# A selective scan on one core: one softplus pass on another engine, and three pieces of TensorE work at other steps

## The chip, the cores and the metric

The kernel runs on one core of a Trainium2 chip. The metric is the device time of one launch in microseconds (us), lower is better. A core has five engines that run their own instruction streams: PE (TensorE, matrix products), DVE (VectorE), ACT (ScalarE), POOL (GpSimd) and SP (SyncE, which here only issues DMAs). Each engine works its stream in order, and they meet at semaphores.

## The reference

Four layers on x of shape 4 x 96 x 64 x 64. Layers 0 and 1 contain a selective scan over four directions (rows, columns, and both reversed), layers 2 and 3 are attention with a feed-forward part. The change lies in the scan alone, which computes for every direction, channel (192) and state (16):

```python
delta = jax.nn.softplus(jnp.einsum('bkrl,kdr->bkdl', dt, dtproj_w) + dtproj_b)
def step(h, t):
    u_t, d_t, b_t, c_t = t
    h = jnp.exp(d_t[..., None] * A) * h + (d_t * u_t)[..., None] * b_t[:, :, None, :]
    return h, jnp.sum(h * c_t, -1)          # one y per channel and time
...
y = y_forward + y_reversed                  # summed over the directions
```

## The kernel before

`scan_phase` runs once per scan layer. Its work is cut into units: one unit is one batch item, one direction and 1024 time steps, for 192 channels and 16 states. Layer 0 (L = 4096) has 64 units, layer 1 (L = 1024) has 16. Half of the units, 40, are of the reverse direction (`d = 1`): in layer 0 four forward units are followed by four reverse ones, in layer 1 they alternate. A reverse unit adds the forward result to its own, so it loads forward y back from DRAM.

A unit has 24 steps (`STEPS`): 8 pairs of states by 3 groups of 64 channels. `place(i)` gives pair and group. One step i, numbered s over all units, is:

- PE: `fill_b` fills one half of the two-slot PSUM tile `ps_b` for step s+2, as soon as scan s is done (eight transposes), then `add_y` adds the product of step s-5 into `ps_y`.
- DVE: in steps 2, 4, 7, 9, 12, 14, 17, 19 and 22 a multiply of the slot by B (L632), then the scan itself (L640).
- ACT: the exponential dA for step s+4 (L485), and three or four pieces of the outer product of delta*u and B (L531).
- POOL: the product of h and C, hc (L682), and every other step a copy of the carried state (L676). It starts an even step when the scan after it is done.
- SP: loads of C, B, delta and the rest, in an order written out by hand in `turn`.

Beside this each unit prepares delta, delta*u and B for a unit to come. These pieces run through one PSUM tile, `ps_x`, which PE fills and ACT drains: semaphores `aux_filled` and `aux_drained`, 11 fills per unit (`AUX`). Tuples name the step in which PE issues each: `B_AT` (turn_b), `DUT_AT` (four turn_du), `DELTA_AT` (three step_sum, the sum of the three parts of delta), `X_AT` (three step_product, whose drain soft_in makes relu and abs). ACT drains a fill one step after PE made it. Softplus is computed on whole 128 x 1536 tiles in steps `SOFT_AT`: e = exp(-|x|) (`ex`), lnx = 1 + e, low = lnx - 1, ln(lnx); POOL then makes low = e - low (L655, `make_low`, step `LOW_AT`), the part that rounding lost. `make_du` (L660) runs at step 18.

Forward y: SP stores y of the unit before, later issues `load_yfwd` into the same tile `ysb` (L242), two DMAs on one semaphore. PE waits for both at step `YFWD_AT` and adds all three groups.

Of the kernel before, what the change touches and what calls it, by code (L numbers as in the profile page):

```python
# [15 lines left out]
DG = D // QD  # L16
# [13 lines left out]
OUT_LEAD = 8  # L30
B_AT = 0
DUT_AT = (1, 3, 6, 8)
DELTA_AT = (11, 13, 16)
X_AT = (18, 20, 22)
YFWD_AT = 21
Y_AT = (2, 3, 5)
SOFT_AT = (0, 3, 6, 8)
LOW_AT, DU_AT = 6, 18
AUX = 11
# [10 lines left out]
def scan_phase(nc, tag, L, dram):  # L50
# [3 lines left out]
    BC = NCH == 4  # L54
    NBLK = CH // P
    PACK = CH + MM
    OUTS = NBLK * QN
    AUX0 = 20
    PREP0 = 4
    with ExitStack() as ctx:  # L60
# [87 lines left out]
        with nc.Block() as block:  # L148
            @block.sync
            def _(sp):  # L150
# [93 lines left out]
                def turn(U, i, d, before, now, after, second, third):  # L244

                    q, od, t0 = after
                    at = U * AUX + AUX0

                    def products(step):
                        sp.wait_ge(prod_done, U * STEPS + (step + 1 + HRING))  # L250

                    def multiplied(pair):
                        sp.wait_ge(mul_done, U * (MUL_PAIRS * DG) + (pair - SP_PAIRS + 1) * DG)

                    sp.wait_ge(aux_drained, at)
                    load_dt(*third)
                    products(3)
                    load_c(2, *now)
                    sp.wait_ge(y_evacuated, U * 3 + 3)
                    store_y(*before)  # L260
                    products(7)
                    load_c(3, *now)
                    multiplied(5)
                    load_b(7, i, *now)
                    products(8)
                    load_c(7, *now)
                    sp.wait_ge(delta_stored, U * 48 + 96)
                    for g in range(DG):
                        load_drep(g, 1 - i)
                    load_rates(od, 1 - i)  # L270
                    sp.wait_ge(aux_drained, at + 5)
                    load_xc(second[0], second[2])
                    load_b16(second[1], second[2])
                    if d:
                        sp.wait_ge(y_stored, U * 32 + 48)
                        load_yfwd(*now)
                    products(13)
                    load_c(0, q, t0)
                    products(14)
                    load_c(4, *now)  # L280
                    multiplied(6)
                    load_b(5, 1 - i, q, t0)
                    sp.wait_ge(aux_drained, at + 8)
                    store_delta(i)
                    products(18)
                    load_c(5, q, t0)
                    products(22)
                    load_c(1, q, t0)
                    products(23)
                    load_c(6, q, t0)  # L290
                    multiplied(7)
                    load_b(6, 1 - i, q, t0)
# [47 lines left out]
            def _(pe):  # L340
# [18 lines left out]

                def add_yfwd(reverse):  # L360

                    pe.wait_ge(yfwd_loaded, reverse * 32 + 32)
                    for g in range(DG):
                        pe.matmul(ps_y[:, g, :], ident[:, :], ysb[:, g, :], start=False, stop=False, skip_group_check=True)

# [7 lines left out]
                def step_sum(W, k):  # L373

                    part = slice(k * MM, (k + 1) * MM)
                    if k == 0:
                        pe.wait_ge(soft_act, W * 4 + 4)
                        wait_alone(pe, prep_step, W * 2 + 1, mark)
                    pe.matmul(ps_x[:, :], ident[:, :], lnx[:, part], start=True, stop=False)
                    pe.matmul(ps_x[:, :], ident[:, :], low[:, part], start=False, stop=False)  # L380
                    pe.matmul(ps_x[:, :], ident[:, :], rl[:, part], start=False, stop=True).then_inc(aux_filled, 1)
# [32 lines left out]
                turn_b()  # L414
                pe.wait_ge(prep_step, 2)
                for j in range(4):
# [4 lines left out]
                for W in (1, 2):  # L421
                    pe.wait_ge(dt_loaded, 96 * (W + 1))
                    for k in range(3):
                        pe.wait_ge(aux_drained, 5 + 6 * W + k)
                        step_product(k)
                    if W == 1:
                        for k in range(3):
                            pe.wait_ge(aux_drained, 14 + k)
                            step_sum(1, k)

                def unit(U, V, d, parity, c):
                    at = U * AUX + AUX0
                    for i in range(STEPS):
# [12 lines left out]
                        if i == B_AT:  # L446
                            pe.wait_ge(b16_loaded, U * 16 + 32)
                            wait_alone(pe, aux_drained, at, mark)
                            turn_b()
                        if i in DUT_AT:  # L450
                            k = DUT_AT.index(i)
                            if k == 0:
                                pe.wait_ge(prep_step, U * 2 + PREP0)
                            pe.wait_ge(aux_drained, at + (1 + k))
                            turn_du(k)
                        if i in DELTA_AT:
                            k = DELTA_AT.index(i)
                            pe.wait_ge(aux_drained, at + (5 + k))
                            step_sum(U + 2, k)
                        if i in X_AT:  # L460
                            k = X_AT.index(i)
                            if k == 0:
                                pe.wait_ge(dt_loaded, U * 96 + 384)
                            pe.wait_ge(aux_drained, at + (8 + k))
                            step_product(k)
                        if d and i == YFWD_AT:
                            add_yfwd(V + c if BC else V)

# [5 lines left out]
            def _(act):  # L474
# [19 lines left out]
                def soft_step(k, at, W, freed=None):  # L494
                    done = W * 4
                    if k == 0:
# [5 lines left out]
                    elif k == 1:  # L502
                        act.wait_ge(soft_act, done + 1)
                        act.activation(lnx[:, :], ex[:, :], ACT.Identity, bias=1.0).then_inc(soft_act, 1)
                    elif k == 2:
                        act.wait_ge(soft_act, done + 2)
                        act.activation(low[:, :], lnx[:, :], ACT.Identity, bias=-1.0).then_inc(soft_act, 1)  # L507
                    else:
                        act.activation(lnx[:, :], lnx[:, :], ACT.Ln).then_inc(soft_act, 1)

# [35 lines left out]
                for k in range(3):  # L546
                    soft_in(0, k)
                for k in range(4):
                    soft_step(k, 0, 0)
# [11 lines left out]
                for W in (1, 2):  # L561
                    act.wait_ge(prep_step, 2 * W - 1)
                    act.wait_ge(dt_loaded, 96 * (W + 1))
                    for k in range(3):
                        soft_in(5 + 6 * W, k)
                    if W == 1:
                        for k in range(4):
                            soft_step(k, 11, 1, (2, 48))
                        for k in range(3):
                            drain_delta(14, k)  # L570

                def unit(U, V, d, parity, c):
                    at = U * AUX + AUX0
                    for i in range(STEPS):
# [7 lines left out]
                        if i in Y_AT:  # L582
# [3 lines left out]
                            drain_y(k, U * STEPS + (LAST[k] + 1 + YLAG + DG - STEPS))  # L586
                        if i == B_AT + 1:
                            drain_b(at + 1, 1 - parity)
                        if i - 1 in DUT_AT:
                            drain_du(at + 2, DUT_AT.index(i - 1), 1 - parity)  # L590
                        if i - 1 in DELTA_AT:
                            drain_delta(at + 5, DELTA_AT.index(i - 1))
                        if i - 1 in X_AT:
                            k = X_AT.index(i - 1)
                            if k == 0:
                                act.wait_ge(dt_loaded, U * 96 + 384)
                            soft_in(at + 8, k)
                        n0 = (i + OUT_LEAD) * (SP_PAIRS * OUTS) // STEPS
                        n1 = (i + 1 + OUT_LEAD) * (SP_PAIRS * OUTS) // STEPS
                        while n0 < n1:  # L600
# [4 lines left out]
                            if p == SP_PAIRS and k0 == 0:  # L605
                                act.wait_ge(aux_drained, at + 5)
                            outer_part(p % SP_PAIRS, parity if p < SP_PAIRS else 1 - parity, k0, k1)
                            n0 = n0 + k1 - k0
                        if i in SOFT_AT:
                            soft_step(SOFT_AT.index(i), U * AUX + (AUX0 - 3), U + 2, (U * 2 + PREP0, U * 48 + 96))  # L610

# [35 lines left out]
            def _(pool):  # L647
# [4 lines left out]
                def make_low(W):  # L652

                    pool.wait_ge(soft_act, W * 4 + 3)
                    pool.tensor_tensor(low[:, :], ex[:, :], low[:, :], ALU.subtract).then_inc(prep_step, 1)  # L655
# [11 lines left out]
                def unit(U, V, d, parity, c):  # L667
                    for i in range(STEPS):
# [16 lines left out]
                        if i == DU_AT:  # L685
                            make_du(U + 2, U * AUX + (AUX0 + 8))

# [1656 lines left out]
```

## Time and profile before

| | us |
|---|---|
| median of 3 runs | 9286.04 (9282.37 to 9294.07) |
| the profiled execution, its own time | 9289.41 |
| its span, first to last instruction | 9287.9 |
| layer 0, first to last scan | 1002.4 to 5496.0 |
| layer 1, first to last scan | 6640.5 to 7797.2 |

Times of instructions come from the one profiled execution. Times in views are counted from the start of the span.

### The profile page before, as it was taken

The page shows a single profiled execution, that of the slowest core. Times are in us where ns is not written, and L with a number is a line of the kernel's source. Part 1 is how long each engine was busy: PE and PEld are TensorE (multiplying, and loading weights), DVE is VectorE, ACT ScalarE, POOL GpSimd, SP SyncE. Part 2 cuts the span into 40 slices and gives each one's busy share as a digit, 9 for nine tenths or more (in the row PEclk, how much of TensorE's full clock was granted, in tenths as well). Part 3 has the DMA queues.
Part 4 walks back from the last instruction along what each step waited for, and adds up shares of the span by engine and source line. Part 5 has one row for each costly group of instructions (what it writes and reads, how often), then busy time and mean ns, then how long its engine had stood idle before and what let it go on. Part 6 is the DMA issues. An engine that isn't in the chain of part 4 may idle for free. (4 is left out here: it accounts for less than half of the span.)

```text
span 9287.9 us, 125207 instructions
## 1 busy us (share of the span) xinstructions
PE 8112.6 (87%) x33788; PEld 3688.5 (40%) x33788; DVE 7674.7 (83%) x6133; ACT 6519.7 (70%) x11656; POOL 5482.7 (59%) x3094
## 2 busy tenths in 40 slices
PE   8997699999999999999999977788699997877777
PEld 2332344444444444444444432233244443222222
DVE  7887599999999999999999978767399997986545
ACT  2221699999999999999999975111499997012444
POOL 1322599999999999999999960000398995000000
PEclk9999899999999999999999989899799998887777
DMA  1232456655655656656565679110355655110000
GB/s 49 79 80 76 103 145 149 148 147 144 150 149 140 155 144 147 152 144 151 147 149 144 149 169 232 37 46 18 84 144 143 150 148 142 32 48 18 14 16 19
DMA packets 377954, 1046.04 MB, mean 113 GB/s; under 512 B 90652, under 2 KB 93884, under 8 KB 372746
## 3 DMA queue, kind: packets, MB, share of 16 engines
q1 hardware_dynamic: 367884, 977.54, 42.5%
q0 software_dynamic: 8672, 58.64, 2.4%
q10 hardware_dynamic: 896, 4.72, 0.2%
q14 instruction: 378, 3.10, 0.1%
q8 instruction: 124, 2.03, 0.1%
HBM read 815.13 MB, written 225.53 MB: 112 GB/s over the span
## 5 line engine op out<-in xcount | busy, mean ns | idle before, releaser
L682 POOL TENSOR_TENSOR scan_hc<-scan_h,scan_crep 128x1024 f32<-128x1024 f32 x1920 | 4515.3, 2374 | 107.4 <-DVE scan_h L640 93.1
L640 DVE TENSOR_TENSOR_SCAN scan_h<-scan_dA,scan_carry,scan_ps_b 128x1024 f32<-128x1024 f32 x1536 | 3517.8, 2334 | 247.9 <-PE scan_ps_b L348 110.1
L531 ACT ACTIVATE scan_outer<-scan_duT,scan_bT 128x192 f32<-128x192 f32 x6452 | 2459.5, 465 | 0.1
L485 ACT ACTIVATE scan_dA<-scan_drep,scan_rates 128x1024 f32<-128x1024 f32 x1928 | 2236.0, 1160 | 56.3 <-DVE scan_h L640 44.6
L356 PE MATMUL scan_ps_y<-scan_hc,scan_sel 128*64 128x512 f32 x7720 | 2103.0, 624 | 0.0
L348 PEld LDWEIGHTS scan_ps_b<-scan_ident,scan_outer 128*128 128x128 f32 x9632 | 1055.9, 142 | 837.8 <-issue 430.8
L348 PE MATMUL scan_ps_b<-scan_ident,scan_outer 128*128 128x128 f32 x9632 | 1323.6, 281 | 65.1 <-DVE scan_h L640 42.6
L632 DVE TENSOR_TENSOR scan_ps_b<-scan_ps_b,scan_brep 128x1024 f32<-128x1024 f32 x720 | 875.1, 1215 | 203.8 <-PE scan_ps_b L348 202.5
L640 DVE TENSOR_TENSOR_SCAN scan_h<-scan_dA,scan_ps_b 128x1024 f32<-128x1024 f32 x384 | 858.0, 2274 | 101.9 <-PE scan_ps_b L348 96.5
L973 POOL COPY front_xct<-front_xcn 96x512 f32 (+1 forms) x80 | 228.0, 2921 | 1134.5 <-ACT front_xcn L1105 1134.5
L348 PEld LDWEIGHTS scan_ps_b<-scan_ident,scan_duT 128*128 128x128 f32 x5760 | 638.8, 142 | 479.2 <-DVE scan_h L640 255.5
L348 PE MATMUL scan_ps_b<-scan_ident,scan_duT 128*128 128x128 f32 x5760 | 789.0, 281 | 42.1 <-DVE scan_h L640 36.9
L1201 DVE SCALAR_TENSOR_TENSOR front_conv<-front_hp,front_dw,front_conv 96x512 f32<-96x512 f32 x992 | 662.1, 738 | 0.0
L1038 PE MATMUL front_ps<-front_hp,front_w 96*96 (+1 forms) x1440 | 634.2, 597 | 8.2 <-DVE front_hp L1149 8.2
L356 PEld LDWEIGHTS scan_ps_y<-scan_hc,scan_sel 128*64 128x64 f32 x7720 | 384.6, 135 | 328.6 <-issue 313.7
L1019 PE MATMUL front_ps<-front_xp,front_diag 96*96 96x512 f32 x864 | 414.0, 640 | 45.3 <-DVE front_xp L1160 45.3
L1105 ACT ACTIVATE front_xcn<-front_ps,front_cb 96x512 f32<-96x512 f32 x80 | 54.6, 683 | 546.2 <-PE front_ps L1038 546.2
L1173 DVE SCALAR_TENSOR_TENSOR front_band<-front_xp,front_dec,front_band 96x1024 f32<-96x1024 f32 (+1 forms) x420 | 428.3, 1097 | 4.3 <-ACT front_hp L1092 4.3
L1533 DVE SCALAR_TENSOR_TENSOR back_rout<-back_pad,back_rec,back_rout 96x1024 f32<-96x1024 f32 (+1 forms) x420 | 428.0, 1097 | 0.0
L655 POOL TENSOR_TENSOR scan_low<-scan_ex,scan_low 128x1536 f32<-128x1536 f32 x84 | 290.4, 3457 | 205.0 <-ACT scan_low L507 205.0
L1423 PE MATMUL back_ps<-back_pad,back_diag 96*96 96x512 f32 x864 | 384.2, 608 | 18.2 <-ACT back_pad L1466 18.2
L1038 PEld LDWEIGHTS front_ps<-front_hp,front_w 96*96 96x96 f32 x1440 | 233.1, 162 | 403.5 <-issue 403.5
(224 smaller groups left out, 8323.9 us busy)
## 6 DMA issues: line engine op xcount, KB each, us to landing
scan_crep<-scratch_c SPq DMA_DIRECT2D x1296, 256.0 KB, 4.3
scan_drep<-scratch_delta SPq DMA_DIRECT2D x492, 256.0 KB, 7.8
scan_brep<-scratch_b SPq DMA_DIRECT2D x488, 256.0 KB, 5.2
scratch_y<-scan_ysb SPq DMA_DIRECT2D x164, 384.0 KB, 4.4
scan_xu<-scratch_xc SPq DMA_DIRECT2D x84, 512.0 KB, 8.9
scratch_delta<-scan_ex SPq DMA_DIRECT2D x84, 512.0 KB, 5.6
scan_ysb<-scratch_y SPq DMA_DIRECT2D x80, 384.0 KB, 10.7
scan_xu<-scratch_xc SPq DMA_DIRECT2D x168, 128.0 KB, 9.2
```

The source lines that it names most:

```text
L348: last = pe.transpose(ps_b[:, i % 2, blk * P:(blk + 1) * P], src.rearrange("p n d -> p (n d)"), ident[:, :])
L356: last = pe.matmul(ps_y[k * QD:(k + 1) * QD, g, :], sel[:, :], hc[:, i % CRING, k * MM:(k + 1) * MM], start=(pair == 0), stop=(i in LAST), ...
L485: act.activation(dA[:, i % ARING, :], drep[parity][g][:, :], ACT.Exp, scale=rates[parity][:, col:col + 1]).then_inc(exp_done, 1)
L531: last = act.activation(outer[(parity + p) % 2][:, blk, :, n, :], duT[parity][:, blk, :, 0, :], ACT.Copy, scale=bT[parity][:, blk, col:col ...
L632: dve.tensor_tensor(ps_b[:, i % 2, :], ps_b[:, i % 2, :], brep[m % 2][:, :], ALU.mult).then_inc(mul_done, 1)
L640: dve.tensor_tensor_scan(h[:, i % HRING, step], dA[:, i % ARING, step], ps_b[:, i % 2, step], start, ALU.mult, ALU.add).then_inc(scan_done, 1)
L682: pool.tensor_tensor(hc[:, i % CRING, :], h[:, i % HRING, :], crep[slot(pair)][:, :], ALU.mult).then_inc(prod_done, 1)
L1019: last = pe.matmul(ps[0:C, bank, :], diag[:, s, t, :], taps(xpv, t // 6, t % 6, 16 * k, 16), start=(t == 0), stop=(t == 35))
L1038: last = pe.matmul(ps[0:C, h, :], w3[:, t, h * C:(h + 1) * C], hpv[:, ds(j * RJ + (HALO - 1 + t // 3), RJ), HALO - 1 + t % 3:HALO - 1 + t ...
L1173: dve.scalar_tensor_tensor(out=out, in0=src, scalar=dec[:, s, t:t + 1], in1=out, op0=ALU.mult, op1=ALU.add).then_inc(band_step, 1)
L1201: dve.scalar_tensor_tensor(out=out, in0=src, scalar=wt, in1=out, op0=ALU.mult, op1=ALU.add).then_inc(conv_step, 1)
L1533: dve.scalar_tensor_tensor(out=out, in0=src, scalar=rec[:, s, t:t + 1], in1=out, op0=ALU.mult, op1=ALU.add).then_inc(rec_step, 1)
```

## The change

The pass low = lnx - 1 goes from ACT to POOL, ahead of POOL's e - low, and `LOW_AT` goes from step 6 to 4; ACT's ln waits for it and moves from step 8 to 7. The second pass stays at step 3. `turn_b` goes from step 0 to step 23 of the unit before, behind the three step products; its ACT drain goes from step 1 to step 0. The third step product goes from step 22 to 21. The three groups of forward y are added at steps 15, 19 and 22 instead of all at 21; the wait for the load stands before the first. The remaining edits renumber semaphore counts; the SP queue's order is as it was.

```diff
-B_AT = 0
+B_AT = 23
 DUT_AT = (1, 3, 6, 8)
 DELTA_AT = (11, 13, 16)
-X_AT = (18, 20, 22)
-YFWD_AT = 21
+X_AT = (18, 20, 21)
+YFWD_AT = (15, 19, 22)
 Y_AT = (2, 3, 5)
-SOFT_AT = (0, 3, 6, 8)
-LOW_AT, DU_AT = 6, 18
+SOFT_AT = (0, 3, 7)
+LOW_AT, DU_AT = 4, 18
...
-    AUX0 = 20
-    PREP0 = 4
+    AUX0 = 21
+    PREP0 = 6
...
-                def add_yfwd(reverse):
-                    pe.wait_ge(yfwd_loaded, reverse * 32 + 32)
-                    for g in range(DG):
-                        pe.matmul(ps_y[:, g, :], ident[:, :], ysb[:, g, :], start=False, stop=False, skip_group_check=True)
+                def add_yfwd(reverse, g):
+                    if g == 0:
+                        pe.wait_ge(yfwd_loaded, reverse * 32 + 32)
+                    pe.matmul(ps_y[:, g, :], ident[:, :], ysb[:, g, :], start=False, stop=False, skip_group_check=True)
...
+                pe.wait_ge(b16_loaded, 32)
+                pe.wait_ge(aux_drained, 20)
+                turn_b()
...
                         if i == B_AT:
-                            pe.wait_ge(b16_loaded, U * 16 + 32)
-                            wait_alone(pe, aux_drained, at, mark)
+                            pe.wait_ge(b16_loaded, U * 16 + 48)
+                            wait_alone(pe, aux_drained, at + 10, mark)
                             turn_b()
...
-                        if d and i == YFWD_AT:
-                            add_yfwd(V + c if BC else V)
+                        if d and i in YFWD_AT:
+                            add_yfwd(V + c if BC else V, YFWD_AT.index(i))
...
-                    elif k == 2:
-                        act.wait_ge(soft_act, done + 2)
-                        act.activation(low[:, :], lnx[:, :], ACT.Identity, bias=-1.0).then_inc(soft_act, 1)
                     else:
+                        act.wait_ge(prep_step, W * 3 + 1)
                         act.activation(lnx[:, :], lnx[:, :], ACT.Ln).then_inc(soft_act, 1)
...
-                        if i == B_AT + 1:
-                            drain_b(at + 1, 1 - parity)
+                        if i == (B_AT + 1) % STEPS:
+                            drain_b(at, 1 - parity)
...
-                    pool.wait_ge(soft_act, W * 4 + 3)
+                    wait_alone(pool, soft_act, W * 3 + 2, mark)
+                    pool.tensor_scalar(low[:, :], lnx[:, :], 1.0, None, ALU.subtract).then_inc(prep_step, 1)
+                    pool.wait_ge(prep_step, W * 3 + 1)
                     pool.tensor_tensor(low[:, :], ex[:, :], low[:, :], ALU.subtract).then_inc(prep_step, 1)
```

## Rows read from the trace of the kernel before

**Rows 1.** The page: busy time, and the granted clock in 40 slices.

```profile
PE 8112.6 (87%) x33788; PEld 3688.5 (40%) x33788; DVE 7674.7 (83%) x6133; ACT 6519.7 (70%) x11656; POOL 5482.7 (59%) x3094
...
PEclk9999899999999999999999989899799998887777
```

**Rows 2.** Busy time by stretch: length, then each engine's busy us (count), clock, DMA.

```profile
2000.00:2500.00 500.00, 475.72 (x2429) 237.28 (x2428) 470.24 (x237) 488.03 (x900) 462.74 (x273) 0.99 0.60 147
```

**Rows 3.** Lines, whole run (durations), then 1500:4500 (busy us, mean ns, idle before).

```profile
L640 DVE TENSOR_TENSOR_SCAN scan_h<-scan_dA,scan_carry,scan_ps_b x1536: 2318/2323/2350, 1002.4 to 5496.0; 128x1024 f32<-128x1024 f32 x192
...
L507 ACT ACTIVATE scan_low<-scan_lnx 128x1536 f32<-128x1536 f32 x43 | 64.5, 1501 | 0.0
...
L655 POOL TENSOR_TENSOR scan_low<-scan_ex,scan_low 128x1536 f32<-128x1536 f32 x43 | 148.8, 3460 | 42.9 <-ACT scan_low L507 42.9
```

**Rows 4.** Waits, 1500:4500: who waited for whom, us in total, times, longest.

```profile
DVE scan_h L640 <- PE scan_ps_b L348: 76.7, 93, 1.0
...
DVE scan_ps_b L632 <- PE scan_ps_b L348: 52.0, 110, 1.6
...
POOL scan_carry L676 <- DVE scan_h L640: 177.5, 156, 2.0
...
PE scan_ps_x L394 <- ACT scan_bT L518: 49.8, 43, 1.4
```

**Rows 5.** Load of forward y: SyncE timeline, these two landings, median of 44.

```profile
3032.67 1.49 SPq L242 DMA_DIRECT2D scan_ysb<-scratch_y  x2
...
DMA to landing us min/median/max: 9.6/10.1/10.5
...
scan_ysb<-scratch_y SPq DMA_DIRECT2D x44, 384.0 KB, 10.6
```

**Rows 6.** TensorE in one reverse unit: start us, us, line, tile, count.

```profile
3035.27 1.09 PE L348 MATMUL scan_ps_b<-scan_ident,scan_duT 128*128 128x128 f32 x8
...
3037.30 1.09 PE L348 MATMUL scan_ps_b<-scan_ident,scan_outer 128*128 128x128 f32 x8
...
3039.33 1.13 PE L379 MATMUL scan_ps_x<-scan_lnx,scan_ident 128*128 128x512 f32 x2
...
3054.22 2.84 PE L364 MATMUL scan_ps_y<-scan_ysb,scan_ident 128*128 128x512 f32 x6
```

**Rows 7.** VectorE in the same unit, same columns.

```profile
2999.53 1.23 DVE L632 TENSOR_TENSOR scan_ps_b<-scan_ps_b,scan_brep 128x1024 f32<-128x1024 f32 x1 [0.68 <-PE scan_ps_b L348]
...
3034.47 2.35 DVE L640 TENSOR_TENSOR_SCAN scan_h<-scan_dA,scan_carry,scan_ps_b 128x1024 f32<-128x1024 f32 x1 [0.84 <-PE scan_ps_b L348]
...
3038.09 4.58 DVE L640 TENSOR_TENSOR_SCAN scan_h<-scan_dA,scan_carry,scan_ps_b 128x1024 f32<-128x1024 f32 x2
...
3043.09 1.23 DVE L632 TENSOR_TENSOR scan_ps_b<-scan_ps_b,scan_brep 128x1024 f32<-128x1024 f32 x1 [0.42 <-PE scan_ps_b L348]
...
3058.10 2.35 DVE L640 TENSOR_TENSOR_SCAN scan_h<-scan_dA,scan_carry,scan_ps_b 128x1024 f32<-128x1024 f32 x1 [0.97 <-PE scan_ps_b L348]
```

**Rows 8.** GpSimd in the same unit, same columns.

```profile
3006.07 4.70 POOL L682 TENSOR_TENSOR scan_hc<-scan_h,scan_crep 128x1024 f32<-128x1024 f32 x2 [0.23 <-issue]
...
3015.19 3.47 POOL L655 TENSOR_TENSOR scan_low<-scan_ex,scan_low 128x1536 f32<-128x1536 f32 x1 [1.18 <-ACT scan_low L507]
...
3018.61 2.39 POOL L682 TENSOR_TENSOR scan_hc<-scan_h,scan_crep 128x1024 f32<-128x1024 f32 x1
```

**Rows 9.** GpSimd, whole run: a fill of the same shape.

```profile
L648 POOL MEMSET scan_ysb<- 128x1536 f32 x2 | 2.8, 1377 | 67.2 <-POOLq L2218 67.2
```

**Rows 10.** Clock: an idle TensorE, two stretches behind it, products at half clock.

```profile
254.45 8.13 PE L1013 MATMUL front_ps<-front_xt,front_fc 96*96 x12 [7.12 <-ACT front_xt L1074]
...
254.50:259.20 4.70, 4.70 (x6) 1.48 (x7) 0.44 (x2) 1.55 (x2) 0.00 (x0) 0.50 0.97 187
...
259.40:264.40 5.00, 4.83 (x11) 1.14 (x9) 1.91 (x5) 3.70 (x5) 0.00 (x0) 1.00 0.87 211
...
1608.15 1.98 PE L356 MATMUL scan_ps_y<-scan_hc,scan_sel 128*64 128x512 f32 x4
```

More of the change, by code:

```diff
@@ L253, in multiplied @@
                         sp.wait_ge(mul_done, U * (MUL_PAIRS * DG) + (pair - SP_PAIRS + 1) * DG)
-                    sp.wait_ge(aux_drained, at)
+                    sp.wait_ge(aux_drained, U * AUX + (AUX0 - 1))
                     load_dt(*third)
@@ L270, in turn @@
                     load_rates(od, 1 - i)
-                    sp.wait_ge(aux_drained, at + 5)
+                    sp.wait_ge(aux_drained, at + 4)
                     load_xc(second[0], second[2])
@@ L282, in turn @@
                     load_b(5, 1 - i, q, t0)
-                    sp.wait_ge(aux_drained, at + 8)
+                    sp.wait_ge(aux_drained, at + 7)
                     store_delta(i)
@@ L376, in step_sum @@
                     if k == 0:
-                        pe.wait_ge(soft_act, W * 4 + 4)
-                        wait_alone(pe, prep_step, W * 2 + 1, mark)
+                        pe.wait_ge(soft_act, W * 3 + 3)
+                        wait_alone(pe, prep_step, W * 3 + 2, mark)
                     pe.matmul(ps_x[:, :], ident[:, :], lnx[:, part], start=True, stop=False)
@@ L414, in _ @@
                 turn_b()
-                pe.wait_ge(prep_step, 2)
+                pe.wait_ge(prep_step, 3)
                 for j in range(4):
@@ L452, in unit @@
                             if k == 0:
-                                pe.wait_ge(prep_step, U * 2 + PREP0)
-                            pe.wait_ge(aux_drained, at + (1 + k))
+                                pe.wait_ge(prep_step, U * 3 + PREP0)
+                            pe.wait_ge(aux_drained, at + k)
                             turn_du(k)
@@ L457, in unit @@
                             k = DELTA_AT.index(i)
-                            pe.wait_ge(aux_drained, at + (5 + k))
+                            pe.wait_ge(aux_drained, at + (4 + k))
                             step_sum(U + 2, k)
@@ L463, in unit @@
                                 pe.wait_ge(dt_loaded, U * 96 + 384)
-                            pe.wait_ge(aux_drained, at + (8 + k))
+                            pe.wait_ge(aux_drained, at + (7 + k))
                             step_product(k)
-                        if d and i == YFWD_AT:
-                            add_yfwd(V + c if BC else V)
+                        if d and i in YFWD_AT:
+                            add_yfwd(V + c if BC else V, YFWD_AT.index(i))
                 chunks(pe, unit)
@@ L494, in soft_step @@
                 def soft_step(k, at, W, freed=None):
-                    done = W * 4
+                    done = W * 3
                     if k == 0:
@@ L547, in _ @@
                     soft_in(0, k)
-                for k in range(4):
+                for k in range(3):
                     soft_step(k, 0, 0)
@@ L561, in _ @@
                 for W in (1, 2):
-                    act.wait_ge(prep_step, 2 * W - 1)
+                    act.wait_ge(prep_step, 3 * W - 1)
                     act.wait_ge(dt_loaded, 96 * (W + 1))
@@ L566, in _ @@
                     if W == 1:
-                        for k in range(4):
-                            soft_step(k, 11, 1, (2, 48))
+                        for k in range(3):
+                            soft_step(k, 11, 1, (3, 48))
                         for k in range(3):
@@ L586, in unit @@
                             drain_y(k, U * STEPS + (LAST[k] + 1 + YLAG + DG - STEPS))
-                        if i == B_AT + 1:
-                            drain_b(at + 1, 1 - parity)
+                        if i == (B_AT + 1) % STEPS:
+                            drain_b(at, 1 - parity)
                         if i - 1 in DUT_AT:
-                            drain_du(at + 2, DUT_AT.index(i - 1), 1 - parity)
+                            drain_du(at + 1, DUT_AT.index(i - 1), 1 - parity)
                         if i - 1 in DELTA_AT:
-                            drain_delta(at + 5, DELTA_AT.index(i - 1))
+                            drain_delta(at + 4, DELTA_AT.index(i - 1))
                         if i - 1 in X_AT:
@@ L596, in unit @@
                                 act.wait_ge(dt_loaded, U * 96 + 384)
-                            soft_in(at + 8, k)
+                            soft_in(at + 7, k)
                         n0 = (i + OUT_LEAD) * (SP_PAIRS * OUTS) // STEPS
@@ L605, in unit @@
                             if p == SP_PAIRS and k0 == 0:
-                                act.wait_ge(aux_drained, at + 5)
+                                act.wait_ge(aux_drained, at + 4)
                             outer_part(p % SP_PAIRS, parity if p < SP_PAIRS else 1 - parity, k0, k1)
@@ L609, in unit @@
                         if i in SOFT_AT:
-                            soft_step(SOFT_AT.index(i), U * AUX + (AUX0 - 3), U + 2, (U * 2 + PREP0, U * 48 + 96))
+                            soft_step(SOFT_AT.index(i), U * AUX + (AUX0 - 4), U + 2, (U * 3 + PREP0, U * 48 + 96))
                 chunks(act, unit)
@@ L685, in unit @@
                         if i == DU_AT:
-                            make_du(U + 2, U * AUX + (AUX0 + 8))
+                            make_du(U + 2, U * AUX + (AUX0 + 7))
                 chunks(pool, unit)
```

## The prediction

> **What bounds the kernel now.** I read the page first, then busy time by stretch, then the groups by line, the waits, and last the timelines of one unit. The page shows four engines busy at once in the scans and TensorE's clock near full there [rows 1]. One stretch of 500 us inside layer 0 shows how close they are: ACT busy 488, PE 476, DVE 470, POOL 463 [rows 2]. With four engines over 92% the busiest one need not be the bound, so I looked for what ends VectorE's waits. The scans of layer 0 span 4494 us for 1536 steps of 24 a unit [rows 3], 70.2 us a unit. In 1500:4500, 42.7 units, DVE waits 76.7 + 52.0 = 128.7 us for PE's fills of `ps_b`, 3.0 us a unit [rows 4], and in the unit shown these waits follow steps with extra PE work: 0.68 us in front of the multiply of step 4, 0.84 and 0.42 behind the step sums, 0.97 behind forward y [rows 7]. The mechanism: `ps_b` has two slots, so PE may fill a slot only when its scan is done and must be through before the next scan ends. A plain step costs PE 2.0 us (the fill at 3035.27 and the next at 3037.30 [rows 6]) against 2.3 us of a scan [rows 3], 3.6 with a multiply. So PE runs a step or less behind, and whatever stops PE for more than about a microsecond stops DVE. ACT is busier, but in its three or four steps of lead (dA is made for step s+4) it can be late without stopping DVE.
>
> **What the change gives.** Three terms.
>
> First, ACT loses a pass of 1.50 us per unit [rows 3], and is a little less late where PE waits for its drains.
>
> Second, the turn of B. Now PE turns B in step 0, ACT drains it in step 1, and PE's first turn of delta*u in step 1 must wait for that drain: 49.8 us in 43 units, 1.2 us each [rows 4]. It reappears as the 0.68 us before the multiply of step 4 [rows 7]. With B turned in step 23 and drained in step 0 this wait goes; I price it at what DVE shows, 0.7 us a unit, 1.4 for a forward and a reverse unit together (below: a pair; there are 40).
>
> Third, forward y in one piece costs PE 2.7 us at step 21 (3054.22 to the next fill) [rows 6] and DVE 0.97 us after it [rows 7]. In three pieces of 0.9 us the last, at 22, is still followed by B at 23, so I give it 0.6 us a pair. Less late drains behind the first step sum and at step 0 I put at 0.4. Sum of the gains: 2.4 us a pair, of the 6.0 that a pair waits now.
>
> **What POOL takes on.** A `tensor_scalar` of 128 x 1536 on POOL is in no row. From below, a fill of that shape, which reads nothing: 1.38 us [rows 9]. From above, the two-input subtract of that shape: 3.46 us [rows 3]. It reads one tensor, so it lies nearer the fill; I take 1.9 us. POOL waits 177.5 us in 42.7 units for DVE ahead of its carry copies, 4.2 us a unit [rows 4], so 1.9 fits and 3.46 nearly fills it. The pair of hc products at steps 4 and 5 starts at 3006.07, the low pass at 3015.19 after 1.18 us of waiting for ACT, the hc of step 7 ends at 3021.0 [rows 8]. In the new order: hc of step 4 to 3008.4, tensor_scalar to 3010.3, subtract to 3013.9, and three hc at 2.4 with a copy, to 3021.2. So the hc of step 7, for which SP waits before a long run of its loads, comes 0.2 us later than now. ACT's ln at step 7 needs the tensor_scalar near 3010.3 and comes about 4 us later than that, so it is covered; if the pass were 4 us longer, it would not be.
>
> The page "GPSIMD Engine Reference" of the Trainium skill, Engine selection, says one-input work on GpSimd runs roughly at line rate and two-input work about twice as slow as VectorE; at its one element a cycle of 1.2 GHz the pass would take an estimated 1.3 us, and the sum would be 24 us lower. No row here shows it.
>
> **What the change costs: the first wait for forward y.** The matmuls were moved, and the wait with them, from step 21 to step 15. The load was not. In the unit shown SP issues its two DMAs in 3032.67 to 3034.16, and they land 9.6 and 10.5 us after their issue; the second is issued about 0.86 us behind the first, at 3033.5, and lands at 3044.0 [rows 5]. Over 44 such DMAs the median is 10.6 us against 10.1 of this pair, so a usual landing is 0.5 later, 3044.5 [rows 5]. The step sums (L379) mark steps 11, 13 and 16; the one of step 16 starts at 3039.33, so the fill at 3037.30 opens step 16 and step 15's own work ends there [rows 6]. At step 21 (3054.22) the load had been there for 10 us, so it costs nothing now. At step 15 PE asks at 3037.3 and gets an answer at 3044.5: 7.2 us. Add 0.4 because PE reaches step 15 that much earlier behind the smaller waits, and 0.1 for POOL: 7.7 us of idle PE in each of the 40 reverse units.
>
> Queued behind it on PE are the fill of step 16 (slot 18), add_y, the step sum of step 16 and the fill of slot 19, and DVE waits for both fills:
>
> - Slot 18 is ready 7.7 + 0.9 (first group) + 1.0 (fill) + 0.1 = 9.7 us after 3037.3, at 3047.0. DVE is through with scan 17 at half of the 4.58 us that began at 3038.09, at 3040.4 [rows 7]. Wait 6.6 us, now none.
> - Slot 19 is ready 1.0 (add_y) + 2.7 (step sum) + 1.0 = 4.7 us later, while scan 18 takes 2.3. Wait 2.4 us, now 0.42 [rows 7]. 2.0 more.
>
> Sum 8.6 us a reverse unit. From step 19 on PE has caught up and the two other groups fit between the step products.
>
> **The clock.** PE is at 0.99 of its clock in the scans [rows 2]. In front of the scan the trace has a case of the same idle length: after 7.12 us without work the next product starts at 254.45, the granted clock is 0.50 (1.2 GHz) until 259.2, and 1.00 (2.4 GHz) in the stretch from 259.4 [rows 10]. At half clock the four products of add_y take 1.98 us instead of about 1.0 [rows 10]. Behind each wait PE would work 4.8 us at half rate and lose 2.4 us, all of it in front of slots 18 and 19. That gives 11.0 us a reverse unit. Bounds: nothing if the clock stays up, 3.4 if it stays low for 7 us, which is the idle time itself.
>
> **The sum.** A pair: +11.0 - 2.4 = +8.6 us. 40 pairs: +344 us. Start-up has an extra turn of B and a POOL pass in two softplus chains per layer, a few us, left out. On the profiled execution's 9289.4 us this makes 9633; its median of runs is 3 us lower, so 9630.
>
> **Rivals.**
> - *The wait is as said, but the clock does not fall* (the scans keep PE busier beforehand than the work before 247 us did): 40 x 2.4 = 98 us less, 9532.
> - *POOL's pass costs like the two-input one.* Then POOL is 1.6 us later at step 7, and SP's loads and the wait are too: 40 x 1.6 = 62 us more, 9692. The fill of the same shape speaks against it.
> - *The load is in time.* This ends on the other side. It needs the landing 7.7 us earlier, before step 15's own work ends. Then all gains stay, less about 1.0 us a pair because the first group (0.9 us of PE) stands ahead of the heaviest step sum: 40 x 1.4 = 56 us gained, 9230; if ACT were the true bound instead and gave its 1.4 us in all 80 units, 9177. For it speaks only that part of the 10.6 us may be queueing behind the loads issued just before, and could shrink; against it, that SP's order and the number of loads in front are unchanged. It decides as soon as PE's wait falls under 2 us.
> - *Nothing changes*, gains and a wait of about 1 to 2 us cancel: the same condition, narrower.
>
> **Chances.** Forecast 0.74, clock stays up 0.09, POOL dear 0.10, load in time 0.05, cancel 0.02. The range: low end from a pass of 1.4 us (-20) and no fall of the clock (-98), 9512; high end from 3.46 us (+62) and 7 us of low clock (+44), 9736. I give 9510 to 9740, which also holds the first two rivals. About 0.2% is what a measurement of this kernel can tell from no change; faster than that 0.05, within it 0.02, slower 0.93.
>
> **What would show it.** The first product from `ysb` in a reverse unit (L364 now) stands behind an idle PE of 7 to 8 us that a DMA ends; the other two groups wait for nothing. DVE's waits for `ps_b` rise from 3.0 to about 7.5 us a unit, nearly all in front of scans 18 and 19 of reverse units. Granted clock in 2000:2500 falls from 0.99 to about 0.97. The wait of delta*u's turn for the drain of B vanishes. ACT's pass group falls from four to three, its busy share to about 0.90. The POOL pass reads between 1.4 and 2.3 us. Forward units shorten by about 1 us. Wrong would be: no DMA behind PE's wait at step 15, or forward units that grow.

## The result: 4.9% slower, by a wait of TensorE for a DMA in every reverse unit

| | before | after |
|---|---|---|
| median, us | 9284.21 (4 runs) | 9737.93 (9732.42 to 9744.81, 4 runs) |
| profiled execution, its own time, us | 9289.41 | 9744.81 |
| forward unit, us | 69.3 | 68.5 |
| reverse unit, us | 70.2 | 82.3 |

The ratio to before is 1.0488, 95% interval 1.047 to 1.0506. The unit times, and the stalls per step told below, are means over the units of both layers in the profiled execution, taken from the starts of the scans; each layer's first unit is left out. A stall before a step is VectorE's idle time in front of its multiply and its scan together. A pair of a forward and a reverse unit grew by 11.3 us; times 40 that is 451 of the 454 us.

The page and one stretch of 500 us of the kernel after, as in [rows 1] and [rows 2]:

```profile
span 9743.3 us, 125325 instructions
...
PE 8196.8 (84%) x33804; PEld 3719.3 (38%) x33804; DVE 7670.6 (79%) x6133; ACT 6410.8 (66%) x11572; POOL 5804.1 (60%) x3178
...
PEclk9998899999999999999999998899799999888777
```

```profile
2000.00:2500.00 500.00, 448.57 (x2274) 223.59 (x2273) 437.98 (x222) 447.45 (x831) 456.42 (x259) 0.97 0.53 131
```

In this stretch every engine is less busy than before, GpSimd too (456 us in place of 463), so none has become the bound by its work: something stops them together. Over the whole run GpSimd works 321 us more than before; its new pass takes 344. The waits of 1500:4500, which answer to [rows 4]:

```profile
DVE scan_h L641 <- PE scan_ps_b L348: 264.4, 88, 14.9
...
PE scan_ps_y L364 <- DMA scan_ysb<-scratch_y: 201.6, 20, 14.0
...
POOL scan_hc L685 <- PE scan_ps_y L356: 163.5, 20, 11.5
POOL scan_carry L679 <- DVE scan_h L641: 120.4, 44, 5.3
...
DVE scan_ps_b L633 <- PE scan_ps_b L348: 79.9, 58, 3.3
```

The second row is new: PE waits 20 times, once in each reverse unit there, 10.1 us each, for the load of forward y; over all 40 reverse units the mean is 9.9. DVE's waits for PE rose from 128.7 to 344.3 us, from 3.0 to 8.7 us a unit. The wait of delta*u's turn for the drain of B (L394 <- scan_bT) is gone.

One reverse unit shows the sequence. PE's timeline around step 15, which answers to [rows 6]:

```profile
3268.14 1.09 PE L348 MATMUL scan_ps_b<-scan_ident,scan_duT 128*128 128x128 f32 x8
3269.16 1.08 PE L356 MATMUL scan_ps_y<-scan_hc,scan_sel 128*64 128x512 f32 x4
3279.56 2.07 PE L364 MATMUL scan_ps_y<-scan_ysb,scan_ident 128*128 128x512 f32 x2 [9.32 <-DMA scan_ysb<-scratch_y]
3281.43 1.91 PE L348 MATMUL scan_ps_b<-scan_ident,scan_outer 128*128 128x128 f32 x8
3283.27 1.98 PE L356 MATMUL scan_ps_y<-scan_hc,scan_sel 128*64 128x512 f32 x4
3285.18 1.12 PE L379 MATMUL scan_ps_x<-scan_lnx,scan_ident 128*128 128x512 f32 x2
```

Step 15's own work ends at about 3270.2, the first product from `ysb` starts at 3279.56. It and the two lines behind it take about twice their usual time (2.07, 1.91 and 1.98 us; the fill and add_y ahead of the wait took 1.09 and 1.08); from 3285.18 the step sum is at its usual 1.12. VectorE meanwhile, as in [rows 7]:

```profile
3270.96 2.35 DVE L641 TENSOR_TENSOR_SCAN scan_h<-scan_dA,scan_carry,scan_ps_b 128x1024 f32<-128x1024 f32 x1
3283.49 2.35 DVE L641 TENSOR_TENSOR_SCAN scan_h<-scan_dA,scan_carry,scan_ps_b 128x1024 f32<-128x1024 f32 x1 [10.18 <-PE scan_ps_b L348]
3288.93 1.23 DVE L633 TENSOR_TENSOR scan_ps_b<-scan_ps_b,scan_brep 128x1024 f32<-128x1024 f32 x1 [3.10 <-PE scan_ps_b L348]
```

Scans 18 and 19 are the two that wait. SyncE and the median landing, as in [rows 5]; the load is issued at 3267.91, two microseconds before PE asks for it:

```profile
3267.91 1.50 SPq L242 DMA_DIRECT2D scan_ysb<-scratch_y  x2
...
scan_ysb<-scratch_y SPq DMA_DIRECT2D x40, 384.0 KB, 10.8
```

GpSimd in the same unit, as in [rows 8], then its two softplus lines over the whole run (busy, mean ns, idle before):

```profile
3238.84 2.37 POOL L685 TENSOR_TENSOR scan_hc<-scan_h,scan_crep 128x1024 f32<-128x1024 f32 x1
3241.18 4.09 POOL L656 TENSOR_SCALAR scan_low<-scan_lnx 128x1536 f32<-128x1536 f32 x1
3245.36 3.47 POOL L658 TENSOR_TENSOR scan_low<-scan_ex,scan_low 128x1536 f32<-128x1536 f32 x1
3248.79 2.37 POOL L685 TENSOR_TENSOR scan_hc<-scan_h,scan_crep 128x1024 f32<-128x1024 f32 x1
...
L656 POOL TENSOR_SCALAR scan_low<-scan_lnx 128x1536 f32<-128x1536 f32 x84 | 344.1, 4096 | 112.9 <-ACT scan_lnx L507 112.9
...
L658 POOL TENSOR_TENSOR scan_low<-scan_ex,scan_low 128x1536 f32<-128x1536 f32 x84 | 291.0, 3464 | 7.0
```

The new pass takes 4.10 us, more than the two-input subtract. For 7.6 us no hc is made, and the hc products for which SyncE waits ahead of its loads come later than before.

The clock, busy time by stretch from ahead of the wait to behind it:

```profile
3262.00:3272.00 10.00, 8.24 (x40) 3.76 (x37) 9.02 (x5) 8.98 (x17) 10.00 (x7) 1.00 1.02 241
3272.00:3283.00 11.00, 3.44 (x10) 2.24 (x10) 1.31 (x1) 0.00 (x0) 5.47 (x4) 0.63 1.06 236
3283.00:3287.00 4.00, 4.00 (x10) 1.16 (x9) 2.35 (x1) 2.19 (x4) 1.66 (x1) 0.72 0.30 73
3287.00:3290.00 3.00, 3.00 (x16) 1.49 (x15) 1.07 (x1) 1.94 (x5) 0.69 (x1) 1.00 0.15 59
```

The granted clock (seventh value, 1.00 is 2.4 GHz) is full ahead of the wait. It falls while TensorE stands idle, is still at half when TensorE resumes, and is full again behind 3287.

### The profile page after: what moved, and what is told of

Read it like the earlier page. It is cut to its first block and busy times, and to the rows that moved or that the text cites. A ratio compares the mean times of both kernels' runs of the same rounds, so it can differ in the third digit from the quotient of the medians.

```text
span 9743.3 us, 125325 instructions
## 1 busy us (share of the span) xinstructions
PE 8196.8 (84%) x33804; PEld 3719.3 (38%) x33804; DVE 7670.6 (79%) x6133; ACT 6410.8 (66%) x11572; POOL 5804.1 (60%) x3178
## 5 line engine op out<-in xcount | busy, mean ns | idle before, releaser
L348 PE MATMUL scan_ps_b<-scan_ident,scan_outer 128*128 128x128 f32 x9632 | 1347.0, 284 | 148.5 <-DVE scan_h L641 94.3
L348 PEld LDWEIGHTS scan_ps_b<-scan_ident,scan_outer 128*128 128x128 f32 x9632 | 1083.2, 145 | 1002.8 <-issue 473.1
L364 PE MATMUL scan_ps_y<-scan_ysb,scan_ident 128*128 128x512 f32 x240 | 173.0, 810 | 397.2 <-DMA scan_ysb<-scratch_y 397.2
L656 POOL TENSOR_SCALAR scan_low<-scan_lnx 128x1536 f32<-128x1536 f32 x84 | 344.1, 4096 | 112.9 <-ACT scan_lnx L507 112.9
## 6 DMA issues: line engine op xcount, KB each, us to landing
scan_ysb<-scratch_y SPq DMA_DIRECT2D x80, 384.0 KB, 10.8
```

The source lines that it names most:

```text
L348: last = pe.transpose(ps_b[:, i % 2, blk * P:(blk + 1) * P], src.rearrange("p n d -> p (n d)"), ident[:, :])
```

## The experiments

Theory: the load of forward y is late at step 15, PE waits, two fills and with them two scans wait, and the clock falls in the idle time. Rivals: GpSimd's pass bounds the unit; the new place of B does; the clock costs nothing; the landing is set by the traffic and not by the place in the queue.

**Forward y whole at step 21 again** (`yfwd_at_21`).

```diff
-YFWD_AT = (15, 19, 22)
+YFWD_AT = 21
...
-                        if d and i in YFWD_AT:
-                            add_yfwd(V + c if BC else V, YFWD_AT.index(i))
+                        if d and i == YFWD_AT:
+                            add_yfwd(V + c if BC else V)
```

> Theory (the first wait for forward y at step 15 is the whole loss): the changed kernel with forward y added in one piece at step 21 again. Reverse units lose the 14.0 us of stall in front of scans 18 and 19 and get back 0.5 there and some 0.7 behind step 21, so about 69.8 us in place of 82.6; forward units stay at 68.8. Sum 9738 - 40 x 12.8 = 9226, between 9210 and 9265. Rival (GpSimd's pass of 4.1 us, or B's new place, is the bound): still over 9600.

Measured 9254.8 us, ratio to before 0.9969 (0.9956 to 0.9981). Reverse units 70.2 us, forward 68.2. The other edits together are a small gain; the whole loss hangs on the place of forward y. The reverse unit came out 0.4 us above the 69.8 expected: forward y in one piece at step 21 now stands behind the third step product. The stall before the next unit's step 0 is 2.3 us in place of 1.0, and that before its step 2 is 0.6 in place of 0.1, while 0.7 us before its step 1 is gone.

**The split alone** (`only_yfwd_split`): the kernel before with the reverse of this diff.

> Theory: the kernel before with only forward y split over steps 15, 19 and 22. TensorE waits some 7.2 us for the load in each reverse unit, and VectorE loses about 10.4 us a unit with the clock at half behind the wait: 9284 + 40 x 10.2 = 9690, between 9650 and 9720. If the clock did not matter: 9590. Rival (GpSimd's pass causes the loss): within 30 us of 9284.

Measured 9647.2 us, ratio 1.0388 (1.037 to 1.0407). PE's wait in 1500:4500:

```profile
PE scan_ps_y L364 <- DMA scan_ysb<-scratch_y: 147.6, 20, 9.7
```

That is 7.4 us each, and 7.45 over all 40, against the 7.2 read from the trace of before. Scans 18 and 19 wait 8.4 + 2.6 us. GpSimd's pass is not needed for the loss. The time is 43 us under the 9690 expected and just outside the stated 9650 to 9720. The expectation took no gain from the split itself: the stall behind step 21 of a reverse unit, 1.0 us before, is 0.2 here, and forward units are 0.4 us shorter.

**The load earlier in SyncE's queue** (`load_early`).

```diff
                     load_c(3, *now)
+                    if d:
+                        sp.wait_ge(y_stored, U * 32 + 48)
+                        load_yfwd(*now)
                     multiplied(5)
...
-                    if d:
-                        sp.wait_ge(y_stored, U * 32 + 48)
-                        load_yfwd(*now)
                     products(13)
```

> Theory: the changed kernel, but SyncE issues the load of forward y right behind the load of C for pair 3, ahead of one load of B, one of C, six of delta and five others, some 9 us earlier. The wait of 10.1 us a reverse unit falls to 0 to 1 us and the time to 9250 to 9300 (it keeps 0.9 us of TensorE work ahead of the last step sum). Rival (the landing is set by the traffic of the DMA engines, not by the place in the queue): the wait stays over 5 us and the time over 9480.

Measured 9250.2 us, ratio 0.9963 (0.9949 to 0.9977). All the loss is gone with the steps of forward y left where the change put them. The median landing:

```profile
scan_ysb<-scratch_y SPq DMA_DIRECT2D x80, 384.0 KB, 5.7
```

The issue moved 9.8 us earlier against scan 8 and the landing 15.1 us: the transfer takes 5.7 us where it is issued ahead of the six loads of delta, and 10.8 behind them. Forward y is there 5.2 us before PE asks for it, and in no reverse unit less than 4.0. So 9.8 of the 15.1 us come from the place in SyncE's queue and 5.3 from a faster transfer; the rival had a third of it.

**The pass back on ScalarE** (`pass_on_act`), and the same with the early load (`pass_act_early`).

```diff
-SOFT_AT = (0, 3, 7)
-LOW_AT, DU_AT = 4, 18
+SOFT_AT = (0, 3, 6, 8)
+LOW_AT, DU_AT = 6, 18
...
+                    elif k == 2:
+                        act.wait_ge(soft_act, done + 2)
+                        act.activation(low[:, :], lnx[:, :], ACT.Identity, bias=-1.0).then_inc(soft_act, 1)
...
-                    pool.tensor_scalar(low[:, :], lnx[:, :], 1.0, None, ALU.subtract).then_inc(prep_step, 1)
```

> Theory: the changed kernel with low = lnx - 1 on ScalarE again (steps 0, 3, 6, 8 and GpSimd's part at step 6). The products of h and C come earlier on GpSimd, with them SyncE's loads, and the wait at step 15 falls from 10.1 to about 7.7 us: 9738 - 40 x 2.4 = 9642, between 9620 and 9680. Rival (the place of the pass has no part in it, or ScalarE is the bound and its extra pass costs 1.4 us a unit): 9740 to 9850.

> The changed kernel with both the pass back on ScalarE and the early load of forward y. Theory (the pass on GpSimd is worth about 1 us a unit once the wait is gone): forward units 69.6, reverse 70.3 us, so 9283 + 40 x 0.5 = 9303, between 9280 and 9325, slower than the early load alone. Rival (the pass on GpSimd only hurts): 9240 or less.

Measured 9668.9 us (1.0408, 1.0383 to 1.0433) and 9303.8 us (1.0022, 1.0013 to 1.0032). The first: PE's wait fell from 9.9 to 7.1 us and reverse units from 82.3 to 79.6, but forward units grew from 68.5 to 69.5. The issue of the load, counted from the start of scan 8, moves with the wait: 21.1 us before, 23.7 with the change, 21.4 here. The second against `load_early`: 54 us slower with no wait in either. So the pass on GpSimd has two sides: it makes the load later, and it relieves ScalarE, worth 0.5 to 1.2 us a unit.

**The pass alone, and B alone** (`only_pool_pass`: the kernel before with the reverse of the last diff; `only_b_turn`: before with `B_AT = 23` and `X_AT = (18, 20, 21)`, so the third step product comes to the step of forward y, which here is still whole at 21).

> The kernel before with only the pass lnx - 1 on GpSimd (its steps 0, 3, 7 and 4), forward y whole at step 21, B turned at step 0. Theory: the load of forward y is later by 2.5 us but still ahead of step 21, so no wait; ScalarE's relief removes small stalls near steps 10 to 13: 9230 to 9285. Rival (the 4.1 us pass fills GpSimd and bounds the unit by itself): over 9300.

> The kernel before with only B turned at step 23 and the third step product at 21. The prediction's price: 0.7 us a unit, 9283 - 56 = 9227. What the runs with both changes suggest: the stall before step 4 goes but 0.5 us comes back before step 2, and little is left: 9265 to 9310.

Measured 9258.6 us (0.997, 0.9958 to 0.9983) and 9303.7 us (1.0019, 1.0009 to 1.0028). The pass alone gains 25 us. B's new place, with the step product that moves for it, loses 20 by the medians. The two profiled executions differ by 3 us only, so the stalls read from them show where waiting moved and not where 20 us were lost. The stall in front of step 4 falls from 0.9 and 0.8 us in forward and reverse units to 0.2 and 0.1. In forward units 0.5 us more stands before step 2, 0.3 more before the scans of steps 11 and 12 together, and 0.2 more before 14. Two waits for ScalarE in 1500:4500, of which the first was 39.5 us before:

```profile
PE scan_ps_x L394 <- ACT scan_duT L527: 40.2, 37, 1.7
...
POOL scan_low L658 <- ACT scan_low L510: 48.7, 37, 2.1
```

In forward units ScalarE starts dA 5.1 us after the scan of step 10 began, 4.7 before: it is later by 0.4 us. The next turn of delta*u waits for its drain just as long as before, and GpSimd waits 48.7 us for the pass in place of 42.9 [rows 3]. That ScalarE is later because VectorE no longer pauses at step 4 fits these numbers and is not shown by a run. Forward y at step 21 behind the step product costs the same here as in `yfwd_at_21`, 2.3 us before the next step 0.

**B back, with the pass, the split and the early load** (`b_back_early`).

> The kernel before with GpSimd's pass, the split of forward y (15, 19, 22) and the early load; B is turned at step 0 and the third step product at 22 as before. Theory (with ScalarE relieved, B's new place is worth 0.3 to 0.6 us a unit): slower than the early load alone (9250) by 20 to 50 us, 9270 to 9300. Rival (B's new place is worth nothing here either): 9250.

Measured 9245.4 us, 0.9957 (0.9941 to 0.9974), against 0.9963 with B at its new place. The intervals overlap: with ScalarE relieved the new place of B is still worth nothing that can be measured, against the 20 to 50 us expected. In forward units the stall before step 4 is 0.6 us here and 0.2 with B at 23, but the one before step 2 is 0.2 here and 0.7 with B at 23. The stall goes to another step, also where ScalarE is not late.

**TensorE kept busy in the wait** (`warm_wait`).

```diff
+                        if d and i == YFWD_AT[0]:
+                            pe.wait_ge(aux_drained, at + 6)
+                            for n in range(10):
+                                pe.matmul(ps_x[:, :], ident[:, :], lnx[:, 0:MM], start=True, stop=True)
                         if d and i in YFWD_AT:
```

> Theory (TensorE's clock falls in the wait and the work behind it runs at half rate): the changed kernel, with ten products of 0.86 us each into the free ps_x tile issued at step 15 ahead of the wait for forward y; nobody reads them. They fill 8.6 of the 9.9 us that TensorE stands idle. The granted clock behind the wait stays up and a reverse unit gets 2.5 us shorter: 9738 - 40 x 2.5 = 9638, between 9615 and 9665. Rival (the clock costs nothing, the stall is the wait itself): 9738.

Measured 9652.6 us, 1.0394 (1.0377 to 1.0412). The granted clock of the stretch is 1.00 in place of 0.97:

```profile
2000.00:2500.00 500.00, 476.85 (x2361) 235.11 (x2360) 444.40 (x225) 453.95 (x844) 463.13 (x263) 1.00 0.55 134
```

Reverse units fell from 82.30 to 80.05: the low clock costs 2.2 us a unit, 85 us in all by the medians, and the rest is the wait itself.

**A cheaper pass** (`ones_tile`), with the early load (`ones_tile_early`), and with forward y at 19, 20 and 22 besides (`best_19`).

```diff
-                    pool.tensor_scalar(low[:, :], lnx[:, :], 1.0, None, ALU.subtract).then_inc(prep_step, 1)
+                    pool.tensor_tensor(low[:, :], lnx[:, :], one[:, 0:1].broadcast_to([P, PACK]), ALU.subtract).then_inc(prep_step, 1)
```

> The changed kernel with GpSimd's lnx - 1 written as a tensor_tensor against a broadcast column of ones. Theory: it costs the 3.46 us of the two-input subtract in place of 4.10, GpSimd's products and SyncE's loads come 0.64 us earlier, and each reverse unit's wait is that much shorter: 9738 - 40 x 0.64 = 9712, between 9695 and 9725. Rival (the length of the pass does not reach the load): 9738. If the broadcast is read slowly, the pass is over 4.1 us and the time over 9738.

> The same with the early load of forward y. Theory: with the wait gone GpSimd has about 1 us a unit to spare, so 0.64 us less of it gives little: 9230 to 9255. Rival (GpSimd bounds the unit): the whole 0.64 x 80 = 51 us, 9200.

> The same, with the three groups of forward y at steps 19, 20 and 22. Theory: the first group no longer stands ahead of the step sum of step 16, whose stall in reverse units falls from 1.47 to 0.57 us; some of it may come back behind step 20: 9200 to 9240, the fastest of all. Rival (another engine takes the gain): as ones_tile_early.

GpSimd's lines in `ones_tile`:

```profile
L658 POOL TENSOR_TENSOR scan_low<-scan_ex,scan_low 128x1536 f32<-128x1536 f32 x84 | 291.2, 3466 | 6.6
L656 POOL TENSOR_TENSOR scan_low<-scan_lnx,scan_one 128x1536 f32<-128x1536 f32 x84 | 231.1, 2752 | 112.6 <-ACT scan_lnx L507 112.6
```

2.75 us, not the 3.46 expected. `ones_tile` measured 9654.1 us (1.0403, 1.0386 to 1.042), 41 us under the 9695 to 9725 expected: the pass is 1.35 us shorter, twice what was priced, the load is issued 1.4 us earlier against scan 8 (22.3), PE's wait is 1.6 us shorter (8.4), the reverse unit 1.9 and the forward unit 0.4. `ones_tile_early`: 9222.6 us, 0.9939 (0.9923 to 0.9956), the fastest of all and 7 us under the range expected. Against `load_early` it gains 28 us; if GpSimd bounded the unit it would have gained all 1.35 x 80 = 108. `best_19`: 9225.6 us, 0.9942 (0.9926 to 0.9959), no different: the stall before scan 19 falls from 1.5 to 0.6 us, and 0.8 comes back before scans 23 and 0.

## Why the prediction came out as it did

- *The wait for forward y at step 15, after which scans 18 and 19 stand still.* Right, and shown by three runs: with forward y at step 21 again the change is a gain (0.9969), the split alone is a loss (1.0388), and an earlier load removes it (0.9963). Its size without the pass was 7.45 us, read as 7.2.
- *GpSimd's pass at 1.9 us, between 1.38 and 3.46.* This step failed: 4.10 us, outside the range of the two rows. One input was taken to mean less than two. Through SyncE's wait for hc it made PE's wait 9.9 us in place of 7.7, 2.2 x 40 = 88 us. That the length of the pass reaches the wait about one for one is shown by `ones_tile`: 1.35 us off the pass, 1.4 off the issue of the load, 1.6 off the wait. With the pass off GpSimd (`pass_on_act`) the wait is 2.8 us shorter. The rival of a dear pass (9692) had the right sign and was still too low. The sentence on the page "GPSIMD Engine Reference" of the Trainium skill, Engine selection, that one-input work runs roughly at line rate, gave an estimated 1.3 us; the measured 4.10 us decides against it for this instruction.
- *The clock, 2.4 us a reverse unit.* `warm_wait` gives 2.2.
- *The stalls.* Forecast 11.0 us more in a reverse unit before scans 18 and 19; measured 13.9 against 0.6 before, so 13.3. The pass, through the wait, is 2.2 of the 2.3 between them.
- *The gains, 2.4 us a pair.* 13.3 less the 11.3 by which a pair grew leaves 2.0. But the parts were wrong, so that the total came out near is luck. The 1.4 us priced for B's turn is not a gain: the stall before step 4 nearly vanishes and the time does not. Alone, with the step product moved onto the step of forward y, it is 20 us slower, and beside the pass and the split it is worth nothing. ScalarE's relief, named and hardly priced, is worth 25 us alone and 54 us beside the other edits. Reading the stall that goes was not enough, as in forward units 0.5 us came back before step 2. What holds PE there was not taken apart.
- *The sum.* 9630 against 9738. With the pass at 4.10 us it would have been 9718. The other 20 us are about 0.5 us a pair, 0.4 of it gains that did not come. Start-up, left out as a few us, took about 11: the first units of the two layers grew from 107.2 and 109.6 us to 113.6 and 113.2, where other forward units shrank by 0.8. The rest of the profiled execution, outside the scans, was 6.5 us shorter.
- *The range, 9510 to 9740.* The time lies 2 us inside it. Its upper end was made of a pass of 3.46 us and 7 us of low clock, and neither is what happened, so that it held is partly luck.

What stays open is why the gains of B's new place come back as other stalls.

## What to carry to other kernels

When a wait moves ahead in program order, find the issue and the landing of what it waits for, and subtract; a load with 10 us to spare at step 21 was 7 us late at step 15. Then ask whether the load can move instead: here that turned 4.9% slower into 0.4% faster, and 0.6% with a cheaper pass. And a stall that is removed is not yet time gained: here 0.4 to 0.8 us a unit went before step 4 and most of it came back before other steps, so the whole unit has to be measured.

## What the runs showed of the hardware

- On GpSimd, 128 x 1536 fp32: `tensor_scalar` with an immediate 4.10 us, `tensor_tensor` on two tiles 3.47, `tensor_tensor` with a broadcast column as second input 2.75, a fill 1.38 [rows 9]. The instruction with one tensor input was the slowest.
- The same load of 2 x 384 KB landed 5.7 us after its issue (median) where it was issued ahead of six loads of delta, and 10.8 us where it was issued behind them.
- TensorE came out of each of the 40 waits of the changed kernel (8.8 to 14.0 us) at half clock, though ahead of the one shown the granted clock was 1.00. Ten products that nobody reads, issued into the wait, left the stretch 2000:2500 at 1.00.
